# An adaLN attention and expert layer: the gates made inside the attention part, with separate waits for c and the tables

## The edit

The gate rows leave `block1`. Their weights are loaded again in `attend`, their matmuls stand at chunks 60, 75, 90 and 105 of the first pass of the maxima, ScalarE copies the raw rows out, and VectorE guards them, one batch entry at a time, in the stream of group 2; the inverses of the gates move from the stream of group 1 to that of group 3. c has a count of its own, so that silu(c) no longer waits for the weights. In `block1` the first block is normalised and transposed ahead of the modulation. In `attend` TensorE waits for the tables and for VectorE's masks after the first pass, at the first score.

```diff
-WIDEN, MOD, GATE_INVERSE, FIRST_PLACES = 20, (30, 34, 38, 42), (60, 80, 100, 120), 140
+WIDEN, MOD, FIRST_PLACES = 20, (30, 34, 38, 42), 140
+GATE_ROWS, GATE_INVERSE = (60, 75, 90, 105), (40, 70, 100, 130)
...
 # block1, SyncE
-                sp.dma_start(ct[:, :, :], c_t.rearrange("(k p) b -> p k b", p=P)).then_inc(setup_in, 16)
+                sp.dma_start(ct[:, :, :], c_t.rearrange("(k p) b -> p k b", p=P)).then_inc(c_in, 16)
...
 # block1, ScalarE
-                act.wait_ge(setup_in, 48)
-                nc.scalar.activation(ce[:, :, :], ct[:, :, :], ACT.Exp, scale=-1.0).then_inc(c_exp, 1)
-                nc.scalar.activation(wqkv_hi[:, :, :], wqkv_s[:, :, :], ACT.Copy).then_inc(wqkv_split, 1)
-                act.wait_ge(ones_set, 2)
+                act.wait_ge(c_in, 16)
+                nc.scalar.activation(ce[:, :, :], ct[:, :, :], ACT.Exp, scale=-1.0).then_inc(wqkv_split, 1)
+                act.wait_ge(id_done, 4)
...
                 root(0, 0)
+                act.wait_ge(setup_in, 32)
+                nc.scalar.activation(wqkv_hi[:, :, :], wqkv_s[:, :, :], ACT.Copy).then_inc(wqkv_split, 1)
                 load(0, 1)
...
 # block1, VectorE: silu_all and the guard of the gates are gone
                 variance(0, 0)
-                gate_guard()
                 normalise(0, 0)
+                modulation()
                 modulate(0, 0, 0)
...
 # block1, TensorE
-                pe.wait_ge(setup_in, 48)
                 pe.wait_ge(id_done, 2)
-                pe.wait_ge(c_steps, 4)
-
-                for b in range(B):
-                    for g, off in ((0, 2 * D), (1, 5 * D)):
-                        for k in range(KK):
-                            mm = nc.tensor.matmul(bank(b)[:, g * D:(g + 1) * D], silu_all[:, k, b, :],
-                                                  wmod_s[:, k, off:off + D], start=(k == 0), stop=(k == KK - 1))
-                mm.then_inc(mod_mm, 1)
...
                 transposes(0, 0)
+                pe.wait_ge(c_steps, 3)
+                pe.wait_ge(setup_in, 32)
+                for w, which in enumerate((0, 1, 3, 4)):
...
+                mm.then_inc(mod_mm, 1)
+                pe.wait_ge(c_steps, 7)
+                pe.wait_ge(wqkv_split, 3)
...
 # attend, ScalarE, ahead of its loop
+                for side, off in enumerate((2 * D, 5 * D)):
+                    act.dma_start(wmod_g[:, :, side, :], wmod[:, off:off + D].rearrange("(k p) n -> p k n", p=P)
+                                  ).then_inc(w_in, 16)
+                for b in range(B):
+                    act.wait_ge(mod_mm, b + 1)
+                    nc.scalar.activation(gates[:, b, :], bank(b), ACT.Copy).then_inc(gate_raw, 1)
...
 # attend, VectorE
+                nc.vector.tensor_copy(silu_all[:, :, :, :], silu[:, :, :].unsqueeze(3).to_broadcast([P, KK, B, P])
+                                      ).then_inc(mask_set, 1)
...
+                def gate_guard(b):
+                    raw = gates[:, b, :]
...
+                    dve.wait_ge(gate_raw, B)
+                    linked(1, nc.vector.tensor_scalar(sign, raw, 0.0, 2.0, ALU.is_ge, ALU.mult))
+                    linked(2, nc.vector.scalar_tensor_tensor(out=size, in0=sign, scalar=1.0, in1=raw,
+                                                             op0=ALU.subtract, op1=ALU.mult))
+                    linked(3, nc.vector.tensor_scalar(size, size, 0.25, None, ALU.max))
+                    linked(4, nc.vector.scalar_tensor_tensor(out=raw, in0=sign, scalar=1.0, in1=size,
+                                                             op0=ALU.subtract, op1=ALU.mult))
...
-                            if c in GATE_INVERSE:
-                                gate_inverse(GATE_INVERSE.index(c))
...
+                        if g == 2 and c in GATE_INVERSE:
+                            gate_guard(GATE_INVERSE.index(c))
+                        if g == BPB - 1 and c in GATE_INVERSE:
+                            gate_inverse(GATE_INVERSE.index(c))
...
 # attend, TensorE
-                pe.wait_ge(tables_set, 2 + HR)
-                pe.wait_ge(mask_set, 3)
                 pe.wait_ge(w_in, 32)
...
+                def gate_rows(b):
+                    if b == 0:
+                        pe.wait_ge(w_in, 64)
+                        pe.wait_ge(mask_set, 4)
+                    for side in range(2):
+                        for k in range(KK):
+                            mm = nc.tensor.matmul(bank(b)[:, side * D:(side + 1) * D], silu_all[:, k, b, :],
+                                                  wmod_g[:, k, side, :], start=(k == 0), stop=(k == KK - 1))
+                    mm.then_inc(mod_mm, 1)
...
+                    if g == 0 and c in GATE_ROWS:
+                        gate_rows(GATE_ROWS.index(c))
...
                 max_turn(0)
+                pe.wait_ge(tables_set, 2 + HR)
+                pe.wait_ge(mask_set, 4)
+                pe.wait_ge(gate_raw, B)
```

More of the change, by code:

```diff
@@ L234, in adaln_layer @@
         gates = sb("gates", [P, B, 2 * D])
+        silu = sb("silu", [P, KK, B])
         w_in = sem("w_in")
         block1(nc, sb, sem, sems, counts, bank, x, wqkv_t, wo_t, rw_t, c_t, wmod, q_parts, k_parts, v_ones,
-               wo_s, rw_s, ident, mod_t, gates, w_in)
+               wo_s, rw_s, ident, mod_t, silu, w_in)
         keep = Keep(before=sb("before", [P, P]), ones=sb("ones_b", [P, P]), lower=sb("lower", [P, E, E]),
@@ L243, in adaln_layer @@
         attend(nc, sb, sem, bank, x, q_parts, k_parts, v_ones, contexts, dens, inverses, rows_out, acc,
-               wo_s, rw_s, ident, mod_t, gates, w_in, keep)
+               wo_s, rw_s, ident, mod_t, gates, w_in, keep, silu, wmod)
         w1_raw = sb("w1_raw", [P, KK, E, W])
@@ L260, in block1 @@
 def block1(nc, sb_, sem, sems, counts, bank, x, wqkv_t, wo_t, rw_t, c_t, wmod, q_parts, k_parts, v_ones,
-           wo_s, rw_s, ident, mod_t, gates, w_in):
+           wo_s, rw_s, ident, mod_t, silu, w_in):
     with ExitStack() as own:
@@ L269, in block1 @@
         ce = sb("ce", [P, KK, B])
[L270 to L273, removed]
         xin = [sb(f"xin{p}", [P, TT, D]) for p in range(2)]
@@ L286, in block1 @@
         vt = [sb(f"vt{p}", [P, TT, H, VW]) for p in range(2)]
-        setup_in = sem("setup_in")
+        c_in, setup_in = sem("c_in"), sem("setup_in")
         id_done = sem("id_done")
-        c_steps, c_exp = sem("c_steps"), sem("c_exp")
+        c_steps = sem("c_steps")
         mod_mm = sem("mod_mm")
-        gate_steps = sem("gate_steps")
-        ones_set = sem("ones_set")
         wqkv_split = sem("wqkv_split")
@@ L342, in _ @@
                 for p in range(2):
-                    nc.gpsimd.memset(vt[p][:, :, :, DK:VW], 1.0).then_inc(ones_set, 1)
-                pool.wait_ge(wqkv_split, 1)
+                    nc.gpsimd.memset(vt[p][:, :, :, DK:VW], 1.0).then_inc(id_done, 1)
+                pool.wait_ge(wqkv_split, 2)
                 nc.gpsimd.tensor_tensor(wqkv_lo[:, :, :], wqkv_s[:, :, :], wqkv_hi[:, :, :].bitcast(F32),
@@ L439, in _ @@
             def _(dve):
-                dve.wait_ge(c_exp, 1)
+                dve.wait_ge(wqkv_split, 1)
                 nc.vector.tensor_scalar(ce[:, :, :], ce[:, :, :], 1.0, None, ALU.add).then_inc(c_steps, 1)
@@ L446, in _, with modulation @@
                 nc.vector.tensor_tensor(silu[:, :, :], ct[:, :, :], ce[:, :, :], ALU.mult).then_inc(c_steps, 1)
[L447 to L451, removed]
+                def modulation():
                     dve.wait_ge(mod_mm, 1)
[L454 to L466, removed]
                     m = bank(4)[:, 0:4 * KK * B].rearrange("p (w k b) -> p w k b", w=4, k=KK)
                     for w in range(4):
-                        nc.vector.tensor_scalar(mod_t[:, w], m[:, w], float(w % 2), None, ALU.add
-                                                ).then_inc(gate_steps, 1)
-                    dve.wait_ge(gate_steps, 8)
+                        nc.vector.tensor_scalar(mod_t[:, w], m[:, w], float(w % 2), None, ALU.add).then_inc(c_steps, 1)
+                    dve.wait_ge(c_steps, 7)
                 def variance(p, i):
@@ L618, in _ @@
                 transposes(0, 0)
+                pe.wait_ge(c_steps, 3)
+                pe.wait_ge(setup_in, 32)
+                for w, which in enumerate((0, 1, 3, 4)):
+                    for half in range(KK):
+                        for k in range(KK):
+                            c0 = which * D + half * P
+                            n0 = (w * KK + half) * B
+                            mm = nc.tensor.matmul(bank(4)[:, n0:n0 + B], wmod_s[:, k, c0:c0 + P],
+                                                  silu[:, k, :], start=(k == 0), stop=(k == KK - 1))
+                mm.then_inc(mod_mm, 1)
+                pe.wait_ge(c_steps, 7)
+                pe.wait_ge(wqkv_split, 3)
                 last = NBLK // 2 - 1
@@ L728, in attend @@
 def attend(nc, sb_, sem, bank, x, q_parts, k_parts, v_ones, contexts, dens, inverses, rows_out, acc,
```

(15 more changed lines are left out.)

## The program it belongs to

```python
# B, S, D, H = 4, 2048, 256, 16; c is 4 x 256, wmod 256 x 1536
mod = (silu(c) @ wmod).reshape(B, 6, 1, D)
sa, ca, ga, sb, cb, gb = (mod[:, n] for n in range(6))
ga = (2 * (ga >= 0) - 1) * maximum(abs(ga), 0.25)      # the gates, guarded
gb = (2 * (gb >= 0) - 1) * maximum(abs(gb), 0.25)
h = layernorm(x) * (1 + ca) + sa
x = x + ga * attention(h, W_qkv, W_o)                  # causal, 16 heads of 16
h = layernorm(x) * (1 + cb) + sb
x = x + gb * experts(h, router_w, w1, w2)              # 8 experts, top 2
return x
```

## The kernel as it stood

| what | value |
|---|---|
| median of 3 runs | 2829.79 us |
| the profiled execution, its own time | 2831.41 us |
| its span | 2829.4 us |
| mean granted clock of TensorE | 0.942 |
| TensorE matmul busy | 2544.4 us (90%) |
| VectorE busy | 2178.0 us (77%) |
| ScalarE busy | 1730.1 us (61%) |
| GpSimd busy | 694.8 us (25%) |

### Profiler output for the unedited kernel

One profiled execution on the slowest core, in us unless ns is written; L12 is line 12 of the kernel. 1 busy time (PEld: TensorE's weight loads), 2 busy tenths in 40 slices (PEclk: granted clock), 3 DMA queues, 4 the chain that ended last, 5 costly groups with the idle time before them and its releaser, 6 DMA issues. The chain is left out here.

```text
span 2829.4 us, 49395 instructions
## 1 busy us (share of the span) xinstructions
PE 2544.4 (90%) x16192; PEld 1298.7 (46%) x16192; DVE 2178.0 (77%) x5272; ACT 1730.1 (61%) x3557; POOL 694.8 (25%) x715
## 2 busy tenths in 40 slices
PE   6977899999999999999999999999986679999990
PEld 5861333333333333333333333333322569999990
DVE  6978898888888788888888888888811857777761
ACT  3650377777666666666666666666674257777760
POOL 3444332100010101011010110101101436555653
PEclk9995799999999999999999999999997689999995
DMA  4989778502404134040341404324013635555548
GB/s 150 318 294 288 283 275 288 167 9 77 92 23 105 38 86 116 13 117 29 95 94 34 119 28 96 75 53 108 22 42 93 195 89 85 93 91 91 87 72 252
DMA packets 217599, 331.29 MB, mean 117 GB/s; under 512 B 27024, under 2 KB 157584, under 8 KB 217360
## 3 DMA queue, kind: packets, MB, share of 16 engines
q1 hardware_dynamic: 137728, 170.68, 21.2%
q0 software_dynamic: 58512, 136.67, 19.2%
q10 hardware_dynamic: 21120, 20.97, 2.3%
HBM read 140.23 MB, written 187.20 MB: 116 GB/s over the span
## 5 line engine op out<-in xcount | busy, mean ns | idle before, releaser
L1010 ACT ACTIVATE probs<-ps 128x512 f32<-128x512 f32 (+3 forms) x2560 | 1195.6, 539 | 694.1 <-PE ps L1290 360.4
L1034 DVE TENSOR_REDUCE early<-ps 128x1 f32<-128x512 f32 x1536 | 1002.9, 685 | 111.5 <-PE ps L1216 105.4
L1216 PE MATMUL ps<-kh,qs 96*128 96x512 bf16 (+3 forms) x2560 | 894.1, 365 | 89.3 <-DVE early L1034 29.9
L1290 PE MATMUL ps<-qs,kh 99*128 99x512 bf16 (+3 forms) x2560 | 834.6, 352 | 22.3 <-ACT probs L1010 17.1
L1306 PE MATMUL ps<-probs,vs 128*32 128x512 f32 (+3 forms) x5120 | 605.5, 545 | 0.0
L1216 PEld LDWEIGHTS ps<-kh,qs 96*128 96x128 bf16 x2560 | 250.2, 99 | 712.4 <-DVE early L1034 317.4
L1030 DVE CUSTOM_DVE_ANT_0 junk<-ps,causal 128x128 bf16<-128x128 f32 (+3 forms) x1024 | 481.1, 484 | 62.2 <-PE ps L1216 57.9
L1290 PEld LDWEIGHTS ps<-qs,kh 99*128 99x128 bf16 x2560 | 247.7, 98 | 302.0 <-ACT probs L1010 189.3
L1705 POOL DMA_INDIRECT acc<-y,to x156 | 250.6, 1606 | 114.1 <-ACT y L1760 68.5
L945 POOL DMA_INDIRECT rows_out<-row,place_a x96 | 95.1, 991 | 732.0 <-DVE place_a L724 684.8
L1294 PE MATMUL ps<-ident_b,causal_b 128*128 128x128 bf16 x1024 | 214.4, 221 | 0.0
(11 more groups left out here) (228 smaller groups left out, 2933.5 us busy)
## 6 DMA issues: line engine op xcount, KB each, us to landing
rows_out<-row POOLq DMA_DIRECT2D x129, 544.0 KB, 3.6
xg<-rows_out SPq DMA_DIRECT2D x39, 544.0 KB, 3.8
v_ones<-vt SPq DMA_DIRECT2D x16, 1024.0 KB, 6.4
vs<-v_ones SPq DMA_DIRECT2D x16, 1024.0 KB, 11.5
contexts<-ctx_out SPq DMA_DIRECT2D x64, 256.0 KB
q_parts<-parts SPq DMA_DIRECT2D x32, 384.0 KB, 4.6
k_parts<-parts SPq DMA_DIRECT2D x32, 384.0 KB, 4.6
qs<-q_parts SPq DMA_DIRECT2D x64, 192.0 KB, 7.4
```

The costliest lines, as they stand in the source:

```text
L1010: nc.scalar.activation(probs[u % PB][:, h, q0:TB], bank(s % SB)[:, q0:TB], ACT.Exp, scale=SCALE).then_inc(exp_done, 1)
L1034: nc.vector.tensor_reduce(early[:, h, t, k0 // CW:k0 // CW + 1], tile, AX.X, ALU.max).then_inc(max_done, 1)
L1216: nc.tensor.matmul(tile[:, 0:w], qh[a % HR][0:STACK, t * P:(t + 1) * P], kh[a % HR][0:STACK, k0:k0 + w], start=True, stop=True).then_inc(m ...
L1290: mm = nc.tensor.matmul(bank(s % SB)[:, q0:TB], kh[a % HR][:, kt * P:(kt + 1) * P], qh[a % HR][:, j * TB + q0:(j + 1) * TB], start=True, s ...
```

## On the chip

The kernel needs nearly the same time, 0.46% less.

The changed kernel takes 2815.39 us, the median of 6 runs (2811.05 to 2818.81), beside 2828.86 us for 6 runs of the kernel before (2822.95 to 2839.38). The ratio is 0.9954, with a 95% interval from 0.9936 to 0.9971: faster by 13.5 us, where 22.8 had been forecast.

What follows compares the result with a forecast made beforehand. It took one serial chain to hold up the start, and TensorE's wait for GpSimd the attention part. Sum: 2829.8 - 20.5 (start) - 8 (tables) + 5 (gate rows) + 1 (guard) = 2807 us, range 2799 to 2817.

Steps and rivals of the forecast that it cites:

- The start: First program part: first projection matmul starts at about 20 us instead of 40.7, 20.5 us gained, all on the path.
- some 3 us more: First part, behind the small modulation matmuls (3.6 us): four additions, the modulation and the high parts, some 3 us.
- The wait for the tables: Start of the attention part: TensorE no longer waits 24.7 us for GpSimd's kh writes; 8 us gained.
- The gate rows in the first pass: First pass of the maxima: each quarter takes 2.4 us or more, buffered chunks hide under 2; about 5 us lost.
- The guard in group 2: Third group of heads, where TensorE leads: some 8 us of VectorE guard work moves there, costing 1 us.
- The other side: Whole projection: clock stays low, 109 us of matmuls take over 0.60 us each, not 0.40; about 2850 us; slower 0.01.

## Afterwards

### Why the prediction was right in its direction and its range, and where it missed

The main cause of the measured outcome is the start of the first program part: the first projection matmul starts at 25.5 us instead of 40.7, 15.2 us gained, all of it kept up to the attention part. Another 8.1 us come from not waiting for GpSimd's tables there, and 13.5 us of the 23.3 are given back, mostly because the moved work stands in bursts. With the early count for c taken away, so that it waits for the weights again, that matmul started at 34.4 us and the kernel took 2826.1 us against 2828.4 before, no difference. So 7 to 9 of the 15.2 us come from normalising and transposing the first block while the weights land, and the rest, 6 to 8 us, from the gates that no longer stand there.

**The start was priced at 20.5 us and gave 15.2.** This is the first term that was mis-sized. The forecast took 3.6 us for the small modulation matmuls from the row of the kernel before and "some 3 us more" behind them. They took 6.96 us, and 5.2 us passed between their end and the first projection. The row was measured behind 9.4 us of gate matmuls, when TensorE had been at work; the change takes just those away, and the matmuls run at the lower clock, 1.2 GHz. That is read off durations: the profile's clock column says 1.00 from 13.4 to 20.3 us, but it also says 1.00 from 25.5 to 28.0 us, where matmuls of 512 columns took the 0.63 us that they take at a clock of 0.50, and not the 0.40 us of later on. With TensorE kept busy by matmuls of the identity the small matmuls took 3.63 us and the projection started at 22.5 us. The Trainium skill, page "TensorE: Matmul & The Clock Gate", section "Part 1: The HAM clock gate", says that the throttled clock is the default and that activity releases it. The traces agree: 6.96 us with only 1.9 us of transposes ahead, 3.63 us behind 9.4 us of matmuls or behind the identity matmuls. The other 2 us of the miss lie behind the matmuls: ScalarE makes the high parts of the first block only after a root for the second block, which waits until 24.2 us, 1.9 us after the first block is modulated. That is read from the order of the operations; no run moved it.

**The wait for the tables was priced at 8 us and gave 8.1.** TensorE waited 24.7 us for GpSimd; now it waits 16.4 us for the first head's loads. With that wait alone put back the first reduction came 8.5 us later and the kernel took 2823.4 us instead of 2815.4.

**The gate rows in the first pass were priced at 5 us and cost 8.8.** The step was right and its size was not: a group of gate matmuls was taken as 2.4 us "or more", a quarter of the 9.44 us that all took at the start of the kernel before, where a matmul took 0.38 us for the most part. In the pass it took 0.63 us for the most part, and the groups 3.4 to 3.6 us each, and VectorE stood for 2.0 to 2.5 us at each of four groups. Set one by one, six chunks apart, the same matmuls left the pass at 87.1 us (86.3 before, 95.1 in the changed kernel) and the kernel at 2806.0 us. The higher clock that came with it, 0.70 over the pass and not 0.59, has a part in that.

**The guard in group 2 was priced at 1 us and cost 5.0.** The forecast argued that TensorE leads there, which is so: VectorE had 14.9 us of idle time in 103.7. The failing step was to take from this that the work would fit. Four linked operations hold VectorE for 2.4 us without a chunk reduced, the four banks fill, and TensorE, the engine that sets the pace, stands. In single operations seven chunks apart they cost 1.1 us. The inverses of the gates, moved from group 1 to group 3, were not in the sum; -2.8 and +2.5 us nearly cancel in this pair of profiles, though the first of the two scatters by 2.5 us.

**The other side**, a clock that stays low through the whole projection, did not happen: the forecast named it as the way in which the change would lose, at about 2850 us. The matmuls of 512 columns took 0.63 us from 26.1 us on and 0.40 us from 29.7 us on. The clock did cost time, but only the 3.3 us of the small matmuls. The price of this case was off by its own figures: 109 us of matmuls that take 0.60 us each in place of 0.40 are 55 us more, which gives 2862 us.

Together the terms of the forecast were 22.5 us of gain, and the stretches show 23.3 gained less 13.5 given back, 9.8. All three mis-sized terms erred on the hopeful side. By the stretches alone the time would be 2829.8 - 9.8 = 2820.0 us, past the forecast's upper end of 2817; that the median of 2815.4 us lies inside the range is in part luck. The measured gain of 13.5 us (8 to 18 by the interval) is larger than 9.8, as the rest of the kernel scatters by some microseconds from run to run: in the profiled run of the kernel before, one group took 123.9 us at clock 0.96 where the changed kernel took 119.4 us at 1.00. Why some executions lose the clock there and others don't is open.

### What to carry to other kernels

In both places of this kernel, a burst of other work in a stream with four buffers cost what it held its engine for beyond those buffers, once on TensorE, which had 7.9 us of idle time in 86.3, and once on VectorE, which had 14.9 us in 103.7: cut such work into single instructions and spread them. With both moved pieces cut up so, and TensorE kept at work at the start, this kernel took 2798.2 us, 28.8 us less than before, twice what the change alone gave (13.5). When a change removes work ahead of a matmul, take the price of that matmul at the lower clock.

### What the runs showed of the hardware

A copy on VectorE that made silu_all took 0.69 us in the first part before and 2.37 us in the changed kernel, where it runs beside GpSimd's writes of the kh tables. A cast of 128x128 beside them took 1.58 us in both kernels; no run has it without them.

```profile
192.65 17.12 POOL L841 MEMSET kh<- 3x2048 bf16 x9
```

```profile
194.52 2.37 DVE L1003 COPY work<-silu 128x1024 f32<-128x1024 f32 x1
```

Reductions that read PSUM took 0.68 to 0.69 us beside them and without them. The Trainium skill, page "SBUF — State Buffer", section "SBUF: two separate sides", says that VectorE and GpSimd share one pair of ports as an exclusive lock for some of VectorE's operations. The trace agrees with that for the copy, whose 0.69 us for 1024 elements became 2.37; it was not taken apart further.

Over the first pass of the maxima the granted clock of TensorE was 0.50 in the kernel before, 0.59 with the gate matmuls added in groups and 0.70 with the same matmuls spread. In both kernels with gate matmuls it stayed at 0.50 until they had begun and was above 0.9 in the 8 us from some 234 us on. Why the spread ones kept it up for longer was not taken apart.
